# A transformer layer in fp32: a fourth group in the FFN's opening and split products with Wo

**Profile.** One profiled execution on the slowest core, in us unless ns is written; L12 is line 12 of the kernel. 1 busy time (PEld: TensorE's weight loads), 2 busy tenths in 40 slices (PEclk: granted clock), 3 DMA queues, 4 the chain that ended last, 5 costly groups with the idle time before them and its releaser, 6 DMA issues. The chain is left out here.

```text
span 467.3 us, 6878 instructions; the slowest of 8 cores (460.6 to 467.3 us)
## 1 busy us (share of the span) xinstructions
PE 421.5 (90%) x2120; PEld 303.7 (65%) x2120; DVE 322.0 (69%) x665; ACT 278.2 (60%) x608; POOL 278.7 (60%) x191
## 2 busy tenths in 40 slices
PE   0856989998999999998999989689999999989995
PEld 0134768674777778674655637467788877878874
DVE  3479798676877777684767479977766988752205
ACT  2242796686878877685667756745544564435524
POOL 0376037999988866575991061147676877634453
PEclk9975899998999999999899999989999999999999
DMA  5995099889898999999640319133333322545872
GB/s 176 293 312 186 1 250 300 230 232 238 197 281 243 270 272 293 277 297 295 206 136 0 92 46 249 44 135 135 126 106 108 125 77 69 177 155 187 229 222 90
DMA packets 50936, 85.95 MB, mean 184 GB/s; under 512 B 7634, under 2 KB 16850, under 8 KB 50644
## 3 DMA queue, kind: packets, MB, share of 16 engines
q1 hardware_dynamic: 33764, 52.48, 36.9%
q10 hardware_dynamic: 17136, 33.03, 25.0%
HBM read 61.90 MB, written 12.58 MB: 159 GB/s over the span
## 5 line engine op out<-in xcount | busy, mean ns | idle before, releaser
L920 POOL TENSOR_TENSOR biasm<-biasm,maskb 128x1024 f32<-128x1024 f32 x64 | 138.1, 2171 | 57.5 <-DMA biasm<-in_fside_Bx16xSxS 57.4
L1743 PE MATMUL psum<-w_ring,g_hi 128*128 128x512 f32 x224 | 72.0, 391 | 1.2 <-POOL g_lo L1912 1.2
L1715 PE MATMUL psum<-h_others,w_ring 128*128 128x512 f32 x240 | 61.5, 402 | 6.9 <-DVE columns L2070 4.7
L1081 PE MATMUL psum<-k_rows,q_rows 96*128 96x512 f32 x128 | 61.3, 479 | 0.5 <-DVE negmax L1352 0.5
L1352 DVE CUSTOM_DVE_ANT_0 prob_last<-psum,biasm 128x512 f32<-128x512 f32 x64 | 43.4, 686 | 26.0 <-PE psum L1081 16.9
L1188 ACT ACTIVATE probT<-psum 128x512 f32<-128x512 f32 x64 | 38.1, 596 | 35.9 <-PE psum L1130 21.8
L1715 PEld LDWEIGHTS psum<-h_others,w_ring 128*128 128x128 f32 x240 | 45.5, 192 | 19.9 <-issue 8.9
L1352 DVE CUSTOM_DVE_ANT_0 prob_first<-psum,biasm 128x512 f32<-128x512 f32 x64 | 43.4, 686 | 18.5 <-PE psum L1081 14.0
L1130 PEld LDWEIGHTS psum<-ident,prob_first 128*128 128x128 f32 x256 | 35.0, 141 | 31.9 <-issue 12.3
L1130 PE MATMUL psum<-ident,prob_first 128*128 128x128 f32 x256 | 49.9, 276 | 5.5 <-ACT rsumT L1198 2.2
L1253 ACT ACTIVATE prob_last<-prob_last,negmax 128x512 f32<-128x512 f32 x64 | 45.7, 715 | 9.7 <-DVE negmax L1352 9.7
(11 more groups left out here) (184 smaller groups left out, 840.8 us busy)
## 6 DMA issues: line engine op xcount, KB each, us to landing
biasm<-in_fside_Bx16xSxS ACTq DMA_DIRECT2D x59, 512.0 KB, 6.7
w_parts<-w_ring SPq DMA_DIRECT2D x16, 512.0 KB, 2.9
w_ring<-w_parts SPq DMA_DIRECT2D x16, 512.0 KB, 4.1
turned_out<-in_L_cond_W SPq DMA_DIRECT2D x16, 256.0 KB, 3.4
k_rows<-k_hi SPq DMA_DIRECT2D x56, 64.0 KB, 5.5
q_rows<-q_hi SPq DMA_DIRECT2D x56, 64.0 KB, 5.1
g_later<-in_L_cond_W SPq DMA_DIRECT2D x12, 256.0 KB, 4.6
biasm<-in_fside_Bx16xSxS SPq DMA_DIRECT2D x5, 512.0 KB, 7.7
```

Of the source, the lines that this page charges most:

```text
L920: pool.tensor_tensor(tile, tile, maskb[:, 2 * half:2 * half + 2, :], ALU.add).then_inc(masked.sem, 1)
L1081: pe.matmul(ps_score[:, (TL * sb_ + n) % NS, :], stacked[0][sg % 2][:, sj % GH, si * P:(si + 1) * P], stacked[1][sg % 2][:, sj % GH, :], s ...
L1715: mm = pe.matmul(ps[:, bank, :], w1r[:, r % WR, w, cols], part_of_h(hand, h, n, c), start=(c == 0 and k == 0 and not onto), stop=(c == 1 a ...
L1743: mm = pe.matmul(ps_out[:, t, :], part_of_g(low, k)[:, cols], w2r[:, k % VR, w, :], start=(m == 0 and n == 0), stop=(m == NF - 1 and n == 2))
```

**Starting point.**

- median of 2 runs: 470.85 us (469.35 to 472.36)
- profiled execution, its own time: 469.2 us
- span of its slowest core: 467.3 us
- PE busy: 421.5 us (90%)
- DVE busy: 322.0 us (69%)
- ACT busy: 278.2 us (60%)
- POOL busy: 278.7 us (60%)
- granted TensorE clock, mean of that core: 0.965

**Task.**

```python
x = _ln(src) * (1.0 + scale) + shift              # per batch: S = D = 512
q, k, v = ((x @ W + b).reshape(B, S, 16, 32).transpose(0, 2, 1, 3) for W, b in ((Wq, bq), (Wk, bk), (Wv, bv)))
scores = jnp.einsum("bhqd,bhkd->bhqk", q / math.sqrt(HEAD_DIM), k) + attention_bias
scores = jnp.where(src_mask, -jnp.inf, scores)
ctx = jnp.einsum("bhqk,bhkd->bhqd", softmax(scores), v).transpose(0, 2, 1, 3).reshape(B, S, D)
x = x + (ctx @ Wo + bo)
h = _ln(x) * g2 + beta2
ff = _gelu2(h @ W1 + b1) @ W2 + b2                # W1 512 x 2048, gelu2(x) = x * sigmoid(1.702 x)
return x + ff                                     # then pairs of columns are rotated by theta and phi
```

**Modification.** A fourth group (EARLY = 4) has its A11 and A12 among the opening products, with PSUM bank 7 for it. The lists of products and of splits are reordered, the high and low parts of the first four ready weights are made in END's slots 0 and 2 (order MADE), the first W1 loads are issued at slot 58 instead of 63, groups 2 and 3 load at END's slot 4. The second batch's products with Wo become three fp32r matmuls of high and low parts: ScalarE makes the high parts of Wo (slots 44 to 51) and of the context (50 to 57, and one with its bias), VectorE the low parts (51 to 57, and END's slot 8). The first W2 part is made before the rows of batch two are normalized.

```diff
         with ExitStack() as then:
-            then.enter_context(nc.sbuf_tensor("below_x1_sum", [P, 4, NC, D], F32R))
+            then.enter_context(nc.sbuf_tensor("below_x1_sum", [P, 6, NC, D], F32R))
             x1_sum = then.enter_context(nc.sbuf_tensor("x1_sum", [P, NC, S], F32))
...
+
+        self.wo_parts = (wq_hi, wk_hi)
+        self.ctx_parts = (self.x_lo, wv_hi)
         self.y = (region[3], region[4])
...
-        self.x1_made = count("x1_made")
+        self.x1_made, self.wo_read = count("x1_made"), count("wo_read")
+        self.wo_hi, self.wo_lo, self.ctx_hi, self.ctx_lo = (count(n) for n in ("wo_hi", "wo_lo", "ctx_hi", "ctx_lo"))
         self.projected, self.y_done, self.aggregated = count("projected"), count("y_done"), count("aggregated")
...
-WR, EARLY = 10, 3
+WR, EARLY = 10, 4
...
 SEQUENCE = [(s, n) for n in (N_A11, N_A12) for s in range(EARLY)]
-SEQUENCE += [(0, N_S1), (0, N_S2), (0, N_S3), (1, N_S2), (0, N_A22), (0, N_S4)]
+SEQUENCE += [(0, N_S1), (0, N_S2), (1, N_S2), (0, N_S3), (0, N_A22), (0, N_S4)]
 FIRST_PARTS = len(SEQUENCE)
...
+MADE = [0, 1, 4, 5, 2, 3, 6, 7]
+FIRST_MADE = 4
+MADE += range(len(MADE), len(SEQUENCE))
+MADE_AT = {r: k for k, r in enumerate(MADE)}
+
 SPLITS = [(N_A11, 0, 0), (N_A12, 0, 2), (N_A11, 1, 1), (N_A12, 1, 3)]
-SPLITS += [(N_S1, 0, 0), (N_S1, 1, 1), (N_S2, 0, 8), (N_S2, 1, 9), (N_S3, 0, 4), (N_S3, 1, 5), (N_S4, 0, 6), (N_S4, 1, 7),
-           (N_A22, 0, 2), (N_A22, 1, 3)]
-
-LOW_ORDER = [*range(10), 12, 13, 10, 11]
+SPLITS += [(N_S1, 0, 0), (N_S1, 1, 1), (N_S2, 0, 8), (N_S2, 1, 9), (N_S3, 0, 4), (N_S3, 1, 5), (N_A22, 0, 2), (N_A22, 1, 3),
+           (N_S4, 0, 6), (N_S4, 1, 7)]
...
-def project_part(pe, hand, e, t, blocks):
-
-    NC = 4
+def project_first(pe, hand, t, c):
+
+    mm = pe.matmul(hand.psum[:, PROJECT_BANK[0][t], :], hand.ctx[0][:, c, t * P:(t + 1) * P], hand.wo[:, c, :],
+                   start=False, stop=(c == 3), skip_group_check=True)
+    if t == NT - 1:
+        mm.then_inc(hand.wo_read.sem, 1)
+    elif c == 3:
+        mm.then_inc(hand.projected.sem, 1)
+
+
+def project_last(pe, hand, t, blocks):
+
     for c in blocks:
-        mm = pe.matmul(hand.psum[:, PROJECT_BANK[e][t], :], hand.ctx[e][:, c, t * P:(t + 1) * P], hand.wo[:, c, :],
-                       start=False, stop=(c == NC - 1), skip_group_check=True)
-        if c == NC - 1:
+        for k, (low, w) in enumerate(((0, 0), (1, 0), (0, 1))):
+            mm = pe.matmul(hand.psum[:, PROJECT_BANK[1][t], :], hand.ctx_parts[low][:, c, t * P:(t + 1) * P],
+                           hand.wo_parts[w][:, c, :], start=False, stop=(c == 3 and k == 2), skip_group_check=True)
+        if c == 3:
             mm.then_inc(hand.projected.sem, 1)
...
     j = NT * e + t
-    hand.projected.wait(dve, j)
+    if j == NT - 1:
+        hand.wo_read.wait(dve, 3)
+    else:
+        hand.projected.wait(dve, j - (j >= NT))
     dve.tensor_tensor(hand.y[e][:, t, :], hand.psum[:, PROJECT_BANK[e][t], :], hand.bo_rows[:, :], ALU.add)\
...
     s, n = SEQUENCE[r]
-    hand.w1_hi.wait(dve, r)
+    hand.w1_hi.wait(dve, MADE_AT[r])
     dve.tensor_tensor(hand.w1_ring[:, r % WR, 1, :], raw_w1(hand, s, n), hand.w1_ring[:, r % WR, 0, :].bitcast(F32), ALU.subtract)\
...
-    hand.hl_done.wait(eng, LOW_ORDER.index(k))
+    hand.hl_done.wait(eng, k)
...
     SUM_AT, NORMALIZE_AT = (41, 45, 49, 53), (47, 50, 54, 59)
+    W1_AT = 58
     POWER_AT = (27, 29)
-    SUM_X_AT = (20, 22, 24, 26)
+    SUM_X_AT = (18, 20, 22, 24)
+    WO_HIGH_AT, WO_LOW_AT = (44, 46, 48, 51), (51, 52, 54, 56)
+    CTX_HIGH_AT, CTX_LOW_AT = (50, 52, 57), (52, 53, 57)
...
                         sp.dma_start(hand.late_cols[:, :], late_columns).then_inc(hand.late_in, 16)
-                    if mode == LAST and slot == H * NT - 1:
-
-                        maxed.wait(sp, b, TL - 1)
+                    if mode == LAST and slot == W1_AT:
+
+                        masked.wait(sp, b, TL // 2 - 1)
+                        maxed.wait(sp, b, TL - 1 - 2 * 4)
                         for s in range(FIRST_GROUPS):
...
                             turn_input(pe, hand, ident, 0, t)
-                        project_part(pe, hand, 0, t, (c,))
+                        project_first(pe, hand, t, c)
                     if mode == LAST and NT * j + i == TURN_AT:
...
                             ctx_done.wait(pe, b, NG - 1)
-                        project_part(pe, hand, 1, t, (c,))
+                        if t == 0:
+                            hand.wo_lo.wait(pe, c)
+                            hand.ctx_lo.wait(pe, c)
+                        project_last(pe, hand, t, (c,))
                     if mode == END and NT * j + i in (5, 6):
...
                         turn_input(pe, hand, ident, 1, t)
-                        project_part(pe, hand, 1, t, range(NC - 1))
+                        project_last(pe, hand, t, range(NC - 1))
                     if mode in WHOLE:
...
+            def late_highs(b, slot):
+
+                if slot in WO_HIGH_AT:
+                    c = WO_HIGH_AT.index(slot)
+                    if c == 0:
+                        act.wait_ge(hand.wo_in, 16 * 2)
+                        proj_done.wait(act, b, qk_order.index(("q", 3)))
+                    act.activation(hand.wo_parts[0][:, c, :], hand.wo[:, c, :], ACT.Copy).then_inc(hand.wo_hi.sem, 1)
+                if slot in CTX_HIGH_AT:
+                    c = CTX_HIGH_AT.index(slot)
+                    if c == 0:
+                        hand.x1_made.wait(act, NC - 1)
+                    if c == 2:
+                        ctx_done.wait(act, b, NG - 1)
+                    act.activation(hand.ctx_parts[0][:, c, :], hand.ctx[1][:, c, :], ACT.Copy).then_inc(hand.ctx_hi.sem, 1)
+
...
                         ctx_scaled.wait(act, b, g)
-                        to = rsumT[:, :] if pb < B - 1 else hand.ctx[1][:, pg, :]
+                        to = (rsumT[:, :] if pb < B - 1 else hand.ctx[1][:, pg, :] if pg < NG - 1
+                              else hand.ctx_parts[0][:, pg, :])
                         act.activation(to, rsumT[:, :], ACT.Identity, bias=bv_col[:, pg:pg + 1]).then_inc(ctx_done.sem, 1)
...
                         late_loads(b, slot)
+                        late_highs(b, slot)
                     if mode == LAST and slot in NORMALIZE_AT:
...
                             high_columns(act, hand, k)
-                    if mode == END and slot == 6:
-
-                        hand.y_done.wait(act, NT - 1)
-                        for r in range(WR - 1):
+                    if mode == END and slot in (0, 6):
+
+                        if slot == 0:
+                            hand.y_done.wait(act, NT - 1)
+                        for r in MADE[:FIRST_MADE] if slot == 0 else MADE[FIRST_MADE:WR - 1]:
                             w1_high(act, hand, r)
...
                             aggregate(b)
+                    if mode == LAST and slot in WO_LOW_AT:
+                        c = WO_LOW_AT.index(slot)
+                        hand.wo_read.wait(dve, c)
+                        hand.wo_hi.wait(dve, c)
+                        dve.tensor_tensor(hand.wo_parts[1][:, c, :], hand.wo[:, c, :], hand.wo_parts[0][:, c, :].bitcast(F32),
+                                          ALU.subtract).then_inc(hand.wo_lo.sem, 1)
+                    if mode == LAST and slot in CTX_LOW_AT:
+                        c = CTX_LOW_AT.index(slot)
+                        hand.ctx_hi.wait(dve, c)
+                        dve.tensor_tensor(hand.ctx_parts[1][:, c, :], hand.ctx[1][:, c, :],
+                                          hand.ctx_parts[0][:, c, :].bitcast(F32), ALU.subtract).then_inc(hand.ctx_lo.sem, 1)
+                    if mode == END and slot == 8:
+                        ctx_done.wait(dve, b, 0)
+                        dve.scalar_tensor_tensor(hand.ctx_parts[1][:, NC - 1, :], rsumT[:, :], bv_col[:, NC - 1:NC],
+                                                 hand.ctx_parts[0][:, NC - 1, :].bitcast(F32), ALU.add, ALU.subtract)\
+                            .then_inc(hand.ctx_lo.sem, 1)
                     before = group_before(mode, b, g)
+                    if mode == END and slot == 2:
+                        for r in MADE[:FIRST_MADE]:
+                            w1_low(dve, hand, r)
                     if before is not None:
...
-                for r in range(WR - 1):
+                for r in MADE[FIRST_MADE:WR - 1]:
                     w1_low(dve, hand, r)
...
     BANK = (X, Y, X, Z, W, Z, W)
+    FIRST_BANK = (X, Y, Z, 7)
...
                 r = EVENT[s, n]
-                bank = (X, Y, Z)[s] if s < EARLY and n in (N_A11, N_A12) else X if (s, n) == (0, N_S2) else BANK[n]
-                w1_lo.wait(pe, r)
+                bank = FIRST_BANK[s] if s < EARLY and n in (N_A11, N_A12) else X if (s, n) == (0, N_S2) else BANK[n]
+                w1_lo.wait(pe, MADE_AT[r])
                 if s == 0:
...
                 elif s == 0 and n in (N_S2, N_S3):
```

(63 more changed lines are left out.)

**After the run.** The edit cost 1.1% of the run time.

The changed kernel takes 474.69 us (median of 11 runs, 473.1 to 478.38), the kernel before 469.33 us beside it (10 runs): ratio 1.0109, 95% interval 1.0080 to 1.0138, so 1.1% slower. The profiled execution took 474.44 us (before 469.2), its slowest core a span of 472.4 us (467.3). All ratios here leave disturbed runs out; medians may hold some of them, so the ratios decide.

The account below looks back on a forecast made before the run. The prediction saw TensorE busy almost throughout, its pauses at the attention-FFN handover nearly all due to VectorE's chain. Shorter products 1.2 plus moved work 2.5 less added work 0.7 gave 3.0 us off 470.85: 467.9 us, range 464.5 to 471.0.

Parts of the forecast that it names:

- The pause at the stage's border stays about as long: At the handover from batch two's attention to the FFN, TensorE's 2.14 us pause hardly changes; two more weight loads precede it.
- The charge of 0.7 us for seven new low parts: Around 250 to 264 us, VectorE's seven new low parts (4.8 us) and ScalarE's up to seven copies cost 0.7 us.
- The 1.2 us for shorter products: 16 products with Wo as three fp32r records save 2.8 us of TensorE, of which 1.2 us was counted as gain.
- The 2.5 us for the moved products and the lists: Moving the fourth group's products into the opening's pauses and reordering VectorE's and GpSimd's work gains about 2.5 us together.
- the 2.8 us counted: The fourth group's two products, 12 records or 2.8 us, leave the FFN's TensorE-bound steady part for pauses.
- VectorE's two more low parts (0.7 us): In the FFN's opening, VectorE pays two more weight low parts before the sum at 308.67 us, 0.36 us each.
- GpSimd's W2 part: GpSimd's first W2 part leaves the place where four low parts took 3.56 us, worth some 0.5 us.
- The way to a slower kernel that I had named: ScalarE and VectorE overload the end of attention, delaying the score tiles and the border by 5 us; total 473 us.

**Why the prediction was wrong.**

I forecast a gain of 3 us and measured a loss of 5.4 us (469.33 to 474.69 us). The main cause is the split of the second batch's products with Wo, and in it the two column blocks of the context that come last: their high and low parts are made at the last moment on a chain on which TensorE and the border between the two program blocks wait. TensorE's pause at that border, 2.14 us before, was 5.82 us with the whole change, 5.49 us with the split alone and 2.83 us with only the two early column blocks split. With the split alone the kernel was 1.48% slower than before (interval 0.95% to 2.01%), with the fourth group alone 0.19% (interval from 0.2% faster to 0.6% slower), and with only the two early column blocks split 0.08% (0.24% faster to 0.39% slower).

**"The pause at the stage's border stays about as long": the step that failed.** It grew from 2.14 to 5.82 us, mean of eight cores. I counted two more W1 loads and TensorE's shorter products, but did not follow the order of VectorE's and ScalarE's instructions. The sum has seven new low parts; the eighth, of the last context block, made right ahead of the border, stands in no term of it. Before, VectorE made nine W1 low parts while ScalarE gave that block its bias, and nobody ahead of the border read the block (core 6):

```profile
...
274.00 0.68 DVE L1427 TENSOR_TENSOR rsumT<-psum,rsumT 128x512 f32<-128x512 f32 x1
274.60 1.28 DVE L301 TENSOR_TENSOR w_ring<-w_first,w_ring 128x256 fp32r<-128x256 f32 x2
...
```

```profile
...
275.99 0.70 ACT L1206 ACTIVATE shared<-rsumT,bv_col 128x512 f32<-128x512 f32 x1
...
```

Now its low part has to be made ahead of the border, from ScalarE's result, and five W1 low parts stand behind it in program order. ScalarE in turn gives the bias only after W1 high parts, and some of these wait for a load. With the split alone VectorE stood idle for 3.36 us between the context's scale and its low part, because ScalarE gave the bias behind nine W1 high parts, among which it had stood 2.55 us for a load (1.24 us before). With that low part put behind the nine W1 low parts, the pause fell from 5.49 to 3.98 us; with the high and low parts of the fourth group put behind the border in the whole change it fell from 5.82 to 4.52 us, so the fourth group's load is a lesser part.

What is left of the longer pause then has an earlier origin. VectorE scales the last context block 16.0 us after the last score product before (on all cores), and 18.8 us after it, on mean, with the split and that low part put last: attention itself ends later. With only the two early blocks split it was 16.0 us again, and the border came 21.10 us after the last score product, as it did before (21.08). So the parts of the third block and of the last are what delays both.

The four W1 low parts that VectorE makes early, in END's slot 2, took 3.63 us while GpSimd was making its sums of W1 (core 7), and four later ones, from 281.39 us on, 1.43 us with GpSimd idle.

```profile
...
269.65 0.73 POOL L300 TENSOR_TENSOR shared<-w_first 128x256 f32<-128x256 f32 x1 [12.90 <-PE psum L1030]
...
276.15 1.18 POOL L305 TENSOR_TENSOR shared<-w_first,shared 128x256 f32<-128x256 f32 x1
...
```

The Trainium skill, page "SBUF — State Buffer", section "Who interferes with whom", says that a VectorE instruction with two SBUF inputs contends with a GpSimd instruction that reads SBUF; by that rule these subtractions would be slow beside GpSimd's sums, and the trace agrees, with 0.91 against 0.36 us each.

**The charge of 0.7 us for seven new low parts** missed too. TensorE's work ahead of the border ended 20.11 us after the last score product instead of 18.94, although three fp32r products are shorter than one fp32 product. A product waited 2.09 us (2.08 to 2.13 on the cores of the kernels with all blocks split) for one low part of the third context block, which comes at the end of scale, bias, high part and low part over two engines, with ScalarE's exponentials between. With the high and low parts for that block and the last left out, TensorE ended at 18.27 us: four of the seven low parts in attention cost it nothing. Whether the other three cost by their place in the order or by their load on VectorE, no run separates.

**The 1.2 us for shorter products** were real work and no gain. TensorE was busy 3.2 us less in all. With the early blocks alone split it was done 0.67 us sooner and then paused 0.69 us longer; VectorE ended its last W1 low part 20.8 us after the last score product in both kernels (core 6 of each).

**The 2.5 us for the moved products and the lists** came down to about 0.8. The rest of the FFN did shorten, from 156.49 to 154.03 us, near the 2.8 us counted. But the opening, from the last transposes of batch two's rows to the second layer's first product, grew from 21.99 to 23.69 us. Of that I had seen VectorE's two more low parts (0.7 us), and not a wait on ScalarE: the high part of one W1 block waits for the fourth group's first product to free its slot of the ring, and that product runs only after batch two's turns. In ScalarE's program it stood ahead of the columns on which VectorE's chain begins, which then idled 1.39 us. With the columns put ahead of it, in the kernel with the fourth group alone, the opening took 22.45 instead of 24.00 us and the kernel 0.36% less than before (interval 0.04% to 0.69%). That is where most of the fourth group's gain had gone. GpSimd's W2 part did leave the low parts of h alone: they took 1.28 and 1.29 us a pair instead of 3.56 us for four. It met VectorE's last normalization instead, which rose from 0.55 us, in the line of before here, to 1.50 us.

```profile
...
287.00 0.55 DVE L2000 TENSOR_SCALAR g_later<-shared,mean_var,rstd 128x512 f32<-128x512 f32 x1 [0.23 <-POOL rstd L339]
...
```

**The clock.** The stage from the border to the end of the transposes of batch two's rows took 11.07 us instead of 10.45, though its products are shorter. The granted clock of the stretch around the longer pause is 0.66 on the slowest core, and the first fp32r products behind it start 0.43 us apart, later ones 0.23, the lower of the clock's two levels against the higher (1.2 against 2.4 GHz). It comes with the longer pause and not with the fourth group: with that alone and a pause of 2.39 us, the stage took 10.14 us on all eight cores. A short pause is no guarantee, though: with the fourth group alone and ScalarE's columns ahead, pause 2.38 us, it took 11.3 us on three of the eight.

The stages from the last score product on add up: to the border +4.85 us (1.17 and 3.68), the turns +0.62, the opening +1.70, the rest -2.46, together +4.7 of the +6.1 us by which the mean of the eight spans grew (463.68 to 469.81). The other 1.4 us is in when the last score product runs, 255.08 against 253.67 us. The kernels with the fourth group alone and with two blocks split had 255.28 and 255.08 there and were level with before in time, so I don't ascribe it to the change; what moves it stays open. The way to a slower kernel that I had named, ScalarE and VectorE delaying the border, to 473 us, had the right place and nearly the size (5 us of delay named, 4.85 measured), but I ascribed it to load; the runs show the order of instructions in front of the border, and leave open how much of the delay inside attention is load.

**What to carry to other kernels.**

When an operand is to be prepared by other engines, ask when its last piece comes and what stands behind that preparation in the same engine's program: the early pieces were free here, the last one puts its whole path, here scale, bias, high part and low part, ahead of a consumer that used to need only the bias. Ahead of a border, TensorE time saved is worth nothing while another engine opens it; follow that engine's list instruction by instruction. And a wait for a free buffer slot belongs behind whatever starts the next chain: moving one such wait past two copies took 1.55 us off the opening.

**What the runs showed of the hardware that I had not expected.**

A pause of the same length did not cost the same on every core. In the kernel before, all eight cores paused 2.14 or 2.15 us at the border; on five of them the eight records behind it took 3.67 us, on three 5.37 us, and on one of those, core 2, the granted clock of the stretch was 0.72. TensorE's timeline of core 2 and its stretch:

```profile
...
275.63 5.37 PE L201 MATMUL psum<-shared 128*128 128x512 f32 x8 [2.15 <-PEq L743]
...
```

```profile
...
274.00:280.00 6.00, 4.37 (x7) 1.86 (x8) 4.11 (x9) 0.00 (x0) 0.00 (x0) 0.72 0.49 120
...
```

With only two blocks split and a pause of 2.83 us on all cores, the eight records took 3.67 us on three cores and 5.37 or 6.75 us on five. After the pauses of 5.4 to 6.8 us of the changed kernel, the slow start showed in the slowest core's and core 0's records at 0.43 us, and the stage of the turns took 10.66 to 11.58 us on all eight.

An fp32 product with 512 columns, two records, cost 0.86 us (three of them at 271.18 us on core 6 before, the next work starting at 273.76) and the three fp32r products in its place about 0.69 us (0.23 us from start to start). So the single form is about a quarter dearer, and 16 such exchanges are worth 2.7 us of TensorE, an estimate from these two figures.
